# GpSimd's row sends in the third phase, split into pairs between the power and bias steps

### What does this kernel compute?

```python
x = x + _L2_xattn_ref(_layernorm(x), ctx_1024, mask_BxS2_bk0, ...)
x = x + _L2_ffn_ref(_layernorm(x), ...)
x = x + _L3_xattn_ref(_layernorm(x), ctx_1024, ...)
x = x + _L3_ffn_ref(_layernorm(x), ...)

def _L3_xattn_ref(inputs, context_sequence, ...):
    att = attention_head(inputs, inputs, inputs, Wk1, Wq1, Wv1, use_mask=True)
    norm = layer_norm(att + inputs, gamma, beta)
    att2 = attention_head(context_sequence, context_sequence, att, Wk2, Wq2, Wv2, use_mask=False)
    norm2 = layer_norm(att2 + norm, gamma, beta)
    h = jax.nn.leaky_relu(norm2 @ W1 + b1, negative_slope=LEAKY_ALPHA)
    ff = h @ W2 + b2
    norm3 = layer_norm(ff + norm2, gamma, beta)
    return jax.nn.relu(norm3)

def _L3_ffn_ref(x, gate_w, w1, w2, w3):
    top_vals, top_idx = jax.lax.top_k(xt @ gate_w.T, TOP_K)   # 2 of 8 experts
    ...
```

### What does the change do?

In `phase3` of GpSimd the eight sends of a group were issued together after both bias steps. Now `powers` can be told its streams, and the order is: power of stream 0, two sends (first tile), power of stream 1, bias of stream 0, two sends (second tile), bias of stream 1, four sends (third and fourth tile), query power. The wait for the zeroed lists, once, moves ahead of the power of stream 0. No instruction is added or taken away, apart from the waits of `scatter`, which is called three times.

```diff
--- before.py
+++ after.py
@@ -2886,9 +2886,9 @@
                 pool.wait_ge(sem("variance" + stream), count)
                 pool.tensor_tensor(RS[:, :], VE[:, :], neg_half[:, :], ALU.pow).then_inc(sem("rstd" + stream), 1)
 
-            def powers(count):
-
-                for u in range(STREAMS):
+            def powers(count, streams=range(STREAMS)):
+
+                for u in streams:
                     part = slice(u * TS, (u + 1) * TS)
                     pool.wait_ge(sem(f"variance_s{u}"), count)
                     pool.tensor_tensor(RS[:, part], VE[:, part], neg_half[:, part], ALU.pow).then_inc(sem(f"rstd_s{u}"), 1)
@@ -2965,14 +2965,23 @@
                     pool.tensor_tensor(n1, n1, rep(row_bias[:, GAM, :], TS), ALU.mult).then_inc(sem("n1_scaled"), 1)
                     pool.wait_ge(sem("n1_scaled"), 2 * g + (u + 1))
                     pool.tensor_tensor(n1, n1, rep(row_bias[:, BET, :], TS), ALU.add).then_inc(sem(f"n1_ready_s{u}"), 1)
-                powers(6 * g + 4)
-                for u in range(STREAMS):
+                def send(part):
+                    if prev is not None:
+                        scatter(prev + (GROUPS + 1), NX, xs3_dram, part)
+
+                def residual_bias(u):
                     pool.wait_ge(sem(f"normed_s{u}"), 3 * g + 3)
                     pool.tensor_tensor(tiles(N2B, u), tiles(N2, u), rep(row_bias[:, BB2, :], TS), ALU.add).then_inc(sem(f"n2_biased_s{u}"), 1)
+
                 if prev == 0:
                     pool.wait_ge(sem("lists3_zeroed"), 16 * zrows3.shape[0])
-                if prev is not None:
-                    scatter(prev + (GROUPS + 1), NX, xs3_dram)
+                powers(6 * g + 4, range(1))
+                send(range(0, 1))
+                powers(6 * g + 4, range(1, 2))
+                residual_bias(0)
+                send(range(1, 2))
+                residual_bias(1)
+                send(range(2, 4))
                 if following is not None:
                     query_power(following)
                 powers(6 * g + 5)
```

### What did one profiled run look like?

How to read it: one execution, slowest core, us unless ns; L and a number is a source line. 1 busy time by engine, 2 the same in 40 slices (tenths; PEclk the granted TensorE clock), 3 DMA queues, 4 the chain that set the end, 5 groups by cost and what they waited for, 6 DMA issues and landing times.

```text
span 1598.8 us, 25717 instructions
## 1 busy us (share of the span) xinstructions
PE 1316.2 (82%) x8174; PEld 1076.9 (67%) x8186; DVE 828.6 (52%) x2347; ACT 449.4 (28%) x1130; POOL 288.1 (18%) x307
## 2 busy tenths in 40 slices
PE   5877578577469897999977877868699999999997
PEld 3544354344347677888855655656588999999996
DVE  2238868868866767122255757575752222222222
ACT  2626326326322323111223232323221111111111
POOL 2000012012020002000224244451521111111111
PEclk9788767768769999999988988988889999999998
DMA  9994023023066276898501001010468988888984
GB/s 342 354 291 128 0 79 128 0 80 127 0 235 216 96 281 243 301 302 296 195 4 36 14 27 54 27 40 1 171 240 311 324 312 310 322 313 307 328 312 148
DMA packets 116319, 291.53 MB, mean 182 GB/s; under 512 B 8192, under 2 KB 90528, under 8 KB 101024
## 3 DMA queue, kind: packets, MB, share of 16 engines
q1 hardware_dynamic: 106032, 273.00, 48.6%
q0 software_dynamic: 10224, 17.77, 4.4%
HBM read 218.84 MB, written 71.90 MB: 182 GB/s over the span
## 4 chain that ended last, share of the span: by engine, by line
PE 51%; issue 20%; DVE 12%; POOL 8%; DMA 4%; ACT 3%; SPq 2%; DVEq 0%; POOLq 0%; ACTq 0%
PE bank L847 47%; POOL expert_rows_in L2922 3%; DMA work<-in_moe 3%; DVE work L2539 2%; DVE stats L1802 1%; ACT work L1481 1%; PE bank L946 1%; POOL rstd L2887 1%; DVE x_stream L2539 1%; PE bank L1194 1%; PE bank L1153 1%; ACT norm_cols L1621 1%; POOL work L2965 1%; DVE extra L2042 1%; DVE mean_var L1806 1%
## 5 line engine op out<-in xcount | busy, mean ns | idle before, releaser
L847 PE MATMUL bank<-norm_cols,work 128*128 128x128 f32 x3424 | 424.1, 278 | 19.2 <-DMA work<-in_moe 10.7
L847 PEld LDWEIGHTS bank<-norm_cols,work 128*128 128x128 f32 x3424 | 413.9, 194 | 33.7 <-issue 21.2
L1796 DVE TENSOR_TENSOR extra<-bank,span 128x256 f32<-128x256 f32 x202 | 85.1, 424 | 375.7 <-ACT span L1580 375.7
L847 PE MATMUL bank<-work,extra 128*128 128x256 f32 x808 | 208.3, 382 | 0.0
L1580 ACT ACTIVATE span<-bank 128x256 f32<-128x256 f32 x202 | 77.6, 384 | 431.8 <-PE bank L847 431.8
L847 PEld LDWEIGHTS bank<-work,extra 128*128 128x128 f32 x808 | 139.4, 192 | 10.9
L3068 POOL DMA_INDIRECT out_x<-att_rows,slot_token x39 | 60.7, 1557 | 341.5 <-ACT att_rows L1590 287.3
L847 PE MATMUL bank<-norm_cols,weights 128*128 128x128 f32 (+2 forms) x480 | 105.4, 382 | 17.2 <-ACT norm_cols L1621 11.0
L2887 POOL TENSOR_TENSOR rstd<-var_eps,neg_half 128x4 f32<-128x4 f32 x18 | 18.3, 1019 | 506.2 <-DVE var_eps L1808 506.2
L847 PEld LDWEIGHTS bank<-norm_cols,weights 128*128 128x128 f32 x480 | 80.2, 226 | 36.2 <-ACT norm_cols L1621 16.6
L847 PE MATMUL bank<-weights,norm_cols 128*128 128x512 f32 (+1 forms) x192 | 88.3, 608 | 8.3 <-ACT norm_cols L1621 5.5
(11 more groups left out here) (362 smaller groups left out, 2002.9 us busy)
## 6 DMA issues: line engine op xcount, KB each, us to landing
work<-in_moe SPq DMA_DIRECT2D x38, 2048.0 KB, 8.1
work<-in_moe SPq DMA_DIRECT2D x70, 1024.0 KB, 9.0
expert_rows_in<-zero SPq DMA_DIRECT2D x3, 5590.0 KB, 46.4
expert_rows_in<-zero SPq DMA_DIRECT2D x3, 5504.0 KB, 36.4
expert_rows_out<-zero SPq DMA_DIRECT2D x3, 5504.0 KB, 22.6
work<-in_moe SPq DMA_DIRECT2D x31, 512.0 KB, 5.7
weights<-in_moe SPq DMA_DIRECT2D x8, 1024.0 KB, 5.5
att_cols<-expert_rows_in SPq DMA_DIRECT2D x39, 130.0 KB
```

What stands on the lines that cost most here:

```text
L847: return pe.matmul(o, l, r, start=a, stop=z)
L1796: return dve.tensor_tensor(o, a, b, op)
```

### How fast was the old version?

| | us |
|---|---|
| median of 3 runs | 1601.06 |
| lowest, highest | 1600.97, 1605.77 |
| span of the profiled execution | 1598.8 |

### What was predicted before the run?

The prediction took a serial chain between VectorE and GpSimd as the bound; 2.95 us in the second group, as much in the third and 0.88 us in the last gave 6.8 us, hence 1594.5 us, within 1592.5 to 1600.0 us.

### Faster or slower?

New time over old: 0.9948, so faster.

| | before | after |
|---|---|---|
| median of 20 runs, us | 1601.94 | 1594.97 |
| lowest to highest, us | 1598.96 to 1609.48 | 1589.64 to 1600.74 |
| the profiled execution: time, span, us | span 1598.8 | 1593.3, 1591.5 |
| mean granted TensorE clock of the profiled execution | 0.884 | 0.888 |

The ratio after to before is 0.9948, 95% interval 0.9939 to 0.9957: 0.5% faster, 7 to 10 us.

What follows compares the result with a forecast made beforehand.

Steps and rivals of the forecast that it cites:

- the sends are on the path, but only for the time that VectorE stands idle: Second group, third phase: eight sends precede the query power; only VectorE's 2.96 us of idle time counts on the path.
- two sends fit into GpSimd's wait for the power of stream 1: GpSimd, third phase: two sends of about 2.5 us together fit into 3.38 us of idle time.
- the four last sends end before the query variance is ready: Second group: these sends end near 966.6 us, just before the variance; the query power starts near 967.2 us.
- the second pair of sends pushes GpSimd's bias of stream 1 back by about 1 us at no cost: Two sends, about 2.5 us, enter a 1.67 us wait; the bias is about 1 us later, its reader some 10 us.
- 2.95 us forecast for each of the two groups: Second and third group: saving of 2.95 us each, from VectorE no longer waiting for the query power.
- the last group, which has no query, gains VectorE's wait of 0.88 us for the power behind its sends: Last group of the third phase: 0.88 us saved, VectorE's wait for the power behind the sends.
- VectorE's chain feeds the next group, so that the gain carries to the experts, less a few tenths: From the third phase to the experts: the 6.8 us should carry, perhaps losing a few tenths to weight loads.
- The prediction took TensorE to be mostly waiting: Around the change: a serial chain runs between VectorE and GpSimd, with TensorE mostly waiting.
- 6.8 us were forecast: Whole change: 2.95 us in the second group, as much in the third, 0.88 us in the last.

### Why was the prediction right in its time and partly wrong in its sum?

The main cause: in the second and third group of the third phase eight row sends (indirect DMAs that GpSimd issues) stood on GpSimd ahead of the query power, its instruction for the query norm of the next group, and VectorE waited for that power at the end of its chain. With sends moved into GpSimd's own waits VectorE no longer waits, which saved 2.18 and 2.15 us in these two groups and 0.99 us in the last, 5.3 us in all. In the traces TensorE also ran parts of the work behind at a higher granted clock, for another 4.4 us. With the old order put back in these two groups alone the kernel took 1601.1 us (0.9987 of the kernel before); with the old order put back in the last group alone, 1596.01 us (0.9956). The measured ratio of the whole change is 0.9948.

- **That the sends are on the path, but only for the time that VectorE stands idle: right.** The idle time of 2.96 us in the second group and its like in the third are gone, and the query power now waits 1.3 us for its input. With the old order put back there, 2.85 us of waiting came back in the third group and 1.50 us in the second, where ScalarE held VectorE up just ahead.
- **That two sends fit into GpSimd's wait for the power of stream 1, and that the four last sends end before the query variance is ready: right.** The power of stream 1 still waits 0.50 to 1.02 us for VectorE after the pair, and the query power is not held by the sends.
- **That the second pair of sends pushes GpSimd's bias of stream 1 back by about 1 us at no cost, as its reader comes some 10 us later: this step failed.** The bias came 0.86 us later, but the prediction asked only who reads its result, not what runs beside it. VectorE's combine step, four instructions that add expert rows, runs there, and the first of them is held until 0.29 us after the bias: the four took 3.44 us in place of 2.62 us. So 2.95 us forecast for each of the two groups came out as 2.18 and 2.15 us. With that bias put ahead of the second pair the combine step took 2.62 us again and the query rows came 0.4 us earlier still.
- **That the last group, which has no query, gains VectorE's wait of 0.88 us for the power behind its sends: about right**, 0.99 us. With the old order put back in that group its wait of 0.85 us returned.
- **That VectorE's chain feeds the next group, so that the gain carries to the experts, less a few tenths: right (in the trace the experts took 0.20 us more), but TensorE's clock was missing from the sum.** The prediction took TensorE to be mostly waiting; in the 20.70 us from the power of stream 0 to the query rows of the second group it was busy for 16.52 us. The stretch behind the second group's query rows took 68.6 us in the two traces with the old order in that group and 65.4 us in the two with the new one: eight matmuls that took 3.51 us before, in a window of mean granted clock 0.66, took 1.99 us at 1.00. Behind the third group it changed nothing (68.16 and 68.18 us). In the last group another 1.2 us was saved behind the wait, by transposes, router matmuls and sixteen further matmuls that ran faster (the last of these 2.85 in place of 3.42 us); this stretch took 29.0 and 29.1 us in the two traces with the old order in the last group and 27.6 to 27.8 us in the three with a new one.

So 6.8 us were forecast; the waits that went away gave 5.3 us, and stretches in which TensorE's clock was higher some 4.4 us, in all 9.7 us between the second group and the experts in the two traces. The runs say 7 us by the medians and 7 to 10 us by the interval. The forecast time of 1594.5 us (1594.97 us measured) is close in part by luck: a term that was too large and one that was left out partly cancel, and the medians show less than the two traces do. That something beyond these waits belongs to the change the runs say too: 5.3 us alone would be a ratio of 0.9967, above the interval of 0.9939 to 0.9957.

The first instruction of the combine step took 1.44 us before and 2.25 us after, where undisturbed ones took 0.47 us; in both it ended 0.29 us behind the bias. The Trainium skill, "SBUF — State Buffer", section "SBUF: two separate sides", has VectorE and GpSimd share one pair of ports as an exclusive lock: of a VectorE instruction with two SBUF inputs and a GpSimd instruction that reads SBUF, the one that starts first holds it for the whole instruction and the other is blocked. The trace agrees in that VectorE's instruction, which has two such inputs, is held to the end of GpSimd's. It does not agree in who goes first: after the change VectorE's instruction started 0.67 us ahead of the bias by the profile, whose times on GpSimd are rough, and was held all the same, for longer than the 1.29 us of the bias. No run shows what held it in that time.

What stays open: why the clock fell in one trace and not in another, and how much of its 4.4 us belongs to the change. In the first group, where no kernel sends rows, the stretch from query rows to the power of stream 0 took 58.5 to 62.5 us in the five traces, at mean granted clocks of 0.88 to 0.77, with nothing moved there. Within the stretch behind the second group's query rows TensorE stood idle for 6.52 us in the kernel before and 4.36 us in the changed one, since its own work ahead of that did not move forward with VectorE's; with the old order put back in the second and third group it was 5.06 us. But with the bias of stream 1 put ahead of the second pair the idle time was 4.13 us, the shortest, and the stretch still took 67.31 us. No run varied that idle time alone.

### What carries over to other kernels?

On an engine that runs its program in order, look at what stands behind a block of DMA issues, and move the issues into waits that this engine has anyway; the gain is the idle time of the reader, not the time of the issues. When an instruction of GpSimd is moved, look at what VectorE does at that moment, not only at who needs the result. Compare traces by stretches between the same two events: a saving in a stretch that holds nothing of the change is a second effect or chance, and has to be looked up, by the granted clock first and in more than one trace.

### What did the runs show of the hardware?

A GpSimd addition of 128x512 in float32 (1.25 to 1.29 us) beside VectorE's combine step added 0.95 or 1.77 us to a step that took 1.67 us undisturbed (at 799.61 us in the kernel before), depending on where it fell: the step's first instruction ended 0.28 or 0.29 us behind the addition in the kernel before, in the changed one and with the bias of stream 1 put first. Indirect sends beside such a step cost it nothing that shows: the second combine step, four instructions of the same form, took 1.66 us beside sends alone.

TensorE's granted clock averaged 0.66 over 5 us that ran at 1.00 in the changed kernel, though ahead of its groups of eight matmuls TensorE had the same waits of 0.69 us for ScalarE in both; ahead of that it had stood idle for 6.52 us before and 4.36 us after, some 10 us earlier, which the run with the bias put first does not bear out as the reason. The Trainium skill, "TensorE: Matmul & The Clock Gate", section "What's actually happening", has two states of this clock, 1.2 and 2.4 GHz, chosen by how busy TensorE has lately been. The trace agrees with two levels: before the change the granted clock stood at 0.50 of full speed in each window of 1 us from 999 to 1002 us and at 1.00 in each from 1003 to 1009 us, and eight matmuls that took 3.51 us mostly at the lower one took 1.99 us at the higher.
